# Attention scores of all head groups in fp32 from four row strips, in batches of three, with two head groups packed in a query and key tile

## The chip, the cores and the metric

One Trainium2 chip, all 8 cores, each with one sample of a batch of 8. The cores share no data. The metric is device time in microseconds of the slowest core, as a median over runs.

## The reference

The kernel is one block of an early-fusion model: tokenise an image at three scales, append text tokens, attention, and a quantised feed-forward part. Cut to what matters:

```python
h = tok(x, W0, W1, W2, Wf, ...)              # 256 image tokens of width 192 (Hilbert-ordered patches)
h = concatenate([h, txt], axis=1)            # + 128 text tokens: S = 384
n = layernorm(h)
q, k, v = (einsum('bsd,hde->bhse', n, W) + b for W, b in (q, k, v))   # 12 heads of 16
probs = softmax(einsum('bhqe,bhke->bhqk', q, k) * 0.25, axis=2)        # over the QUERY axis
h = h + einsum('bhqk,bhke->bhqe', probs, v) @ Wo + bo
h = h + ffn_quantised(layernorm(h))          # 192 -> 768 -> 192, rounded weights and activations
```

The softmax runs over queries for each key. So the kernel computes scores with keys on the partitions and 384 queries along the free axis; the sum of each row is a number per key, and it is multiplied into the values, not into the probabilities. Everything is float32 at the interface.

## The kernel before

**Shape of the work.** Every engine has one program, written out by hand; semaphores connect them. 384 tokens are T = 3 tiles of 128. 12 heads are 3 groups of 4. A *unit* is one head and one tile of keys: 3 x 3 x 4 = 36 units, in the order group, key tile, head. For each unit u: TensorE writes scores 128 x 384 in a PSUM bank (`scores(u)`, L963), VectorE takes the negative maximum over the row (`negative_max`, L640), ScalarE takes the exponential with that bias and the row's sum (L447). For each four units n: VectorE inverts the sums (`inverse_sums`, L644), POOL multiplies them into the values (`scale_values`, L355, writes `vs`), TensorE adds probabilities times `vs` to the context (`context`, L988 for groups 0 and 1, `last_context`, L998 for group 2).

**Ahead of attention.** Patches are gathered by one-hot matmuls and embedded; `tokens(t)` (L874) ends image tile t in PSUM. Then the norm: statistics and scaling on VectorE, the inverse root on POOL (`first_norm`, L311), transposes on TensorE (`turn_x`, L887), copies to `xT` on ScalarE. `query_key` (L898) projects one tile of tokens, two contraction halves, fp32; each fp32 matmul is two instructions in the trace. `values` (L906) does the same for v.

**Scores of group 0.** q and k of head j lie on partitions 32j to 32j + 15, the other 16 rows of the strip are zero, and a score is a 32-row fp32 matmul (L981) from the row strip of its head.

**Scores of groups 1 and 2.** q and k are split in three bf16 parts each: VectorE copies them to `full` (L630), takes part 0 (L634) and part 1 (L638), POOL the remainders (L351, L353). SP writes the parts to `cut` in DRAM (L280) and reads them back as stacks of six 16-row slots, `stackq` and `stackk` (L284 to L292, seven transfers per group). A score is one 96-row bf16 matmul (L985). The first score of group g waits for `stack_in[g - 1]` (L984).

**Banks and order.** Scores rotate over four banks, `SCORE_BANK = (3, 4, 7, 5)`; unit u waits for the exponential of unit u - 4 (L976). What goes between the scores is set by tables (`QK2_AFTER`, `VALUES_AFTER`, `CONTEXT_AFTER`, `PARTS_AFTER`) in the loop at L1025. The residual (L879) goes behind u = 20, `project(0)` behind u = 34. `stay_busy` (L817) adds matmuls of zeros of 512 columns; `BUSY` and `FILLED` say how many and where.

**Queues.** SP issues loads in order (L255 to L263), waits for the reciprocals of the feed-forward scales, writes them to `recrow` and issues w1f, raw1, raw2, w2f and wo (L269 to L274), then the transfers of `cut` and the stacks. POOL's order is: norms and scaling of wqkv (L343), rounding of two pieces of w1 (L347), `lower_parts` of both groups, then `vs` blocks with a rounding behind each of the blocks 1 to 5 (L369).

**Behind attention.** `project(1)` (L1014), second norm, quantised feed-forward, two stores. The change leaves this as it is.

Of the kernel before, what the change touches and what calls it, by code (L numbers as in the profile page):

```python
# [12 lines left out]
ALU = mybir.AluOpType  # L13
# [16 lines left out]
BUSY = {"start": 9, "rows": 1, "one-hot": 2, "text": 1, "scores": 1, "second norm": 8, "hidden": 1}  # L30
# [26 lines left out]
SLOTS, LOADS = 6, 7  # L57

CONTEXT_AFTER = (14, 16, 18, 22, 26, 29)
CONTEXT_READ, INV_LAG = 29, 2
# [3 lines left out]
VALUES_AFTER, VALUES_READ = (4, 5), (6, 7)  # L66

QK2_AFTER, PARTS_AFTER = (2, 3, 4), ((0, 0, 2), (5, 6, 8))

FILLED = (11, 12, 13, 15, 16)  # L70
# [9 lines left out]
C_IDENT, C_ONE = 0, 128  # L80
N_CONST = C_ONE + 1
# [4 lines left out]
A_Q0, A_QK, A_K0, A_V = 0, 128, 384, 512  # L86
# [6 lines left out]
def build(nc, a, out):  # L93
    ctx = ExitStack()
    with ctx:
# [3 lines left out]
        def sem(name):  # L99
# [49 lines left out]
        q0, k0 = sb("q0", [128, S]), sb("k0", [128, S])  # L149
        full, rest = sb("full", [128, GROUPS - 1, S]), sb("rest", [128, GROUPS - 1, S])  # L150
        parts = sb("parts", [128, GROUPS - 1, 3, S], BF16)
        stackq, stackk = (sb("stackq", [SLOTS * DH, GROUPS - 1, HEADS, S], BF16),
                          sb("stackk", [SLOTS * DH, GROUPS - 1, HEADS, S], BF16))
# [37 lines left out]
        cut = nc.dram_tensor("cut", (GROUPS - 1, 3, DH, 2, HEADS, S), BF16, kind="Internal").ap()  # L191
# [3 lines left out]
        def by_tiles(columns, n):  # L195

            return columns[:].rearrange("p (t n) -> p t n", t=T)[:, (slice(0, 3, 2), slice(1, 2))[n]]
# [15 lines left out]
        OUT = (1, 2, 0)  # L213
        V_COLS = slice(D, 2 * D)
        Q0_BANK, K0_BANK, QK_BANK = (3, 6), (4, 7), (5, 6)
        SCORE_BANK, CTX_BANK = (3, 4, 7, 5), 6
# [11 lines left out]
        wscaled_in, wrounded_in = sem("wscaled_in"), sem("wrounded_in")  # L228
# [6 lines left out]
        q0_in, k0_in, q0_read, k0_read, qk_in = sem("q0_in"), sem("k0_in"), sem("q0_read"), sem("k0_read"), sem("qk_in")  # L235
        full_in, part1_in, rest_in, part2_in, part3_in = sem("full_in"), sem("part1_in"), sem("rest_in"), sem("part2_in"), sem("part3_in")
        v_in, v_read = sem("v_in"), sem("v_read")
        cut_in = [[sem(f"cut_in{g}{part}") for part in range(3)] for g in range(1, GROUPS)]
        stack_in = [sem(f"stack_in{g}") for g in range(1, GROUPS)]
# [14 lines left out]
        def _(sp):  # L254
# [13 lines left out]
            sp.dma_start(recrow[:, HID:HID + D].rearrange("o (p m) -> (o p) m", p=LANES), recs[:, HID // LANES:]).then_inc(recrow_in, 16)  # L268
            sp.dma_start(w1f[:], a["w1f"]).then_inc(ffnw_in, 16)  # L269
# [5 lines left out]


            for g in range(GROUPS - 1):
                for part, ready in enumerate((part1_in, part2_in, part3_in)):
                    sp.wait_ge(ready, g + 1)
                    sp.dma_start(cut[g, part].rearrange("e k h n -> (k h) e n"), parts[:, g, part, :]).then_inc(cut_in[g][part], 16)  # L280
                rows = [slice(DH * first, DH * last) for first, last in ((0, 2), (2, 4), (4, 5), (5, 6), (0, 4))]
                q, k = cut[g, :, :, 0], cut[g, :, :, 1]
                sp.wait_ge(cut_in[g][0], 16)
                sp.dma_start(stackq[rows[0], g], q[0:1].broadcast_to([2, DH, HEADS, S])).then_inc(stack_in[g], 16)  # L284
                sp.dma_start(stackq[rows[2], g], q[0]).then_inc(stack_in[g], 16)
                sp.dma_start(stackk[rows[3], g], k[0]).then_inc(stack_in[g], 16)
                sp.wait_ge(cut_in[g][1], 16)
                sp.dma_start(stackk[rows[4], g], k[0:2].unsqueeze(0).broadcast_to([2, 2, DH, HEADS, S])).then_inc(stack_in[g], 16)
                sp.dma_start(stackq[rows[1], g], q[1:2].broadcast_to([2, DH, HEADS, S])).then_inc(stack_in[g], 16)
                sp.wait_ge(cut_in[g][2], 16)  # L290
                sp.dma_start(stackk[rows[2], g], k[2]).then_inc(stack_in[g], 16)
                sp.dma_start(stackq[rows[3], g], q[2]).then_inc(stack_in[g], 16)  # L292
# [7 lines left out]
        def _(pool):  # L300
# [881 lines left out]
```

## Time and profile before

| what | us |
|---|---|
| runs | 94.69, 96.26, 304.86 |
| median of the runs | 96.26 |
| the profiled execution | 95.39 |
| its slowest core's span (core 6) | 93.6 |
| spans of all cores, 0 to 7 | 87.3, 88.8, 87.7, 87.6, 86.0, 87.6, 93.6, 89.3 |
| busy on core 6: TensorE, VectorE, ScalarE, POOL | 70.7, 53.5, 41.2, 33.4 |
| moved per core | 5.57 MB |

The span runs from a core's first to its last instruction; the time holds 1.8 us around it. Times in the trace count from the start of each core's span. TensorE's clock is shown as a share of 2.4 GHz: 1.00, or 0.50 for 1.2 GHz. TensorE's ends are modelled, so a step is best read from one start to the next. In the chain of waits "issue" is time in which an engine waited for nothing that the profile shows.

### The profile page before, as it was taken

To read this page: it belongs to the slowest core of one execution; us is meant where nothing else is said; L and a number is where in the kernel's file an instruction comes from. 1 tells how busy PE (TensorE), PEld (TensorE's weight loads), DVE (VectorE), ACT (ScalarE), POOL (GpSimd) and SP (SyncE) were. 2 spreads that over 40 slices of the span, in tenths; PEclk is the share of its full clock that TensorE was granted. 3 is DMA by queue.
4 is the path that set the end of the run, shared out by engine and by line. 5 is a ranking of instruction groups with operands and counts; after the bars stand their busy time and mean duration, and the time that the engine had idled before them with its cause. 6 is when DMAs were issued, how large, how long until landed. Compare 5 with 4: busy or idle time off the path is not lost.

```text
span 93.6 us, 1750 instructions; the slowest of 8 cores (86.0 to 93.6 us)
## 1 busy us (share of the span) xinstructions
PE 70.7 (76%) x651; PEld 41.3 (44%) x651; DVE 53.5 (57%) x156; ACT 41.2 (44%) x111; POOL 33.4 (36%) x63
## 2 busy tenths in 40 slices
PE   6977999980799999996930999804979792595930
PEld 2254989840499964752200224301117460333520
DVE  2229999940360139447620689813889289449560
ACT  5079321240002344535930349940989930396000
POOL 5600004500259403303760093960741129175020
PEclk9999999999755899999655579999579999965598
DMA  0899448737200000332321042110000000000004
GB/s 11 107 228 258 96 46 222 137 52 221 91 0 7 0 0 1 88 87 87 99 87 46 17 98 63 42 50 7 0 0 0 0 7 0 0 0 0 0 0 126
DMA packets 3606, 5.57 MB, mean 59 GB/s; under 512 B 636, under 2 KB 2694, under 8 KB 3598
## 3 DMA queue, kind: packets, MB, share of 16 engines
q1 hardware_dynamic: 3406, 5.02, 22.7%
q0 software_dynamic: 192, 0.44, 1.8%
q8 instruction: 5, 0.08, 0.4%
q14 instruction: 3, 0.02, 0.1%
HBM read 4.57 MB, written 0.89 MB: 58 GB/s over the span
## 4 chain that ended last, share of the span: by engine, by line
PE 40%; DMA 24%; DVE 15%; issue 6%; ACT 6%; SPq 3%; POOL 2%; DVEq 0%; POOLq 0%
DMA stackq<-cut 10%; DMA cut<-parts 9%; PE PS L903 8%; DMA idxcol<-in_idxcol 6%; PE PS L981 5%; PE PS L800 5%; ACT probs L447 4%; PE PS L909 3%; PE PS L1075 3%; DVE negmax L642 2%; PE PS L877 2%; PE PS L820 2%; DVE probs L521 2%; DVE hhi L753 1%; PE PS L891 1%
## 5 line engine op out<-in xcount | busy, mean ns | idle before, releaser
L447 ACT ACTIVATE probs<-PS,negmax 128x384 f32<-128x384 f32 x36 | 20.7, 581 | 16.6 <-DVE negmax L642 16.3
L642 DVE TENSOR_REDUCE negmax<-PS 128x1 f32<-128x384 f32 x36 | 19.2, 549 | 14.3 <-PE PS L985 9.3
L985 PE MATMUL PS<-stackq,stackk 96*128 96x384 bf16 x24 | 7.4, 383 | 8.5 <-DMA stackq<-cut 7.8
L820 PE MATMUL PS<-const-float32-0.0 128*128 128x512 bf16 x29 | 11.8, 511 | 0.8 <-PEq L1176 0.8
L981 PE MATMUL PS<-q,k 32*128 32x384 f32 x24 | 8.6, 566 | 0.8 <-ACT probs L447 0.8
L985 PEld LDWEIGHTS PS<-stackq,stackk 96*128 96x128 bf16 x24 | 2.1, 105 | 15.1 <-ACT probs L447 5.2
L903 PEld LDWEIGHTS PS<-xT,wqkv 97*128 97x128 f32 (+1 forms) x48 | 7.2, 229 | 2.6 <-issue 2.6
L903 PE MATMUL PS<-xT,wqkv 97*128 97x128 f32 (+1 forms) x48 | 8.2, 324 | 0.0
L359 POOL TENSOR_TENSOR vs<-v,inv 128x64 f32<-128x64 f32 x9 | 2.6, 292 | 14.4 <-DVE inv L647 14.4
L309 POOL TENSOR_TENSOR rstd<-vareps,minushalf 128x1 f32<-128x1 f32 x6 | 3.3, 562 | 12.0 <-DVE vareps L569 9.2
L800 PE MATMUL PS<-tabparts,probs 128*128 128x48 bf16 x252 | 7.1, 183 | 0.1
L447 ACT ACTIVATION_READ_ACCUMULATOR probs<-PS,negmax 128x1 f32 x36 | 7.2, 199 | 0.0
L800 PEld LDWEIGHTS PS<-tabparts,probs 128*128 128x128 bf16 x252 | 6.9, 96 | 0.5 <-issue 0.2
L995 PE MATMUL PS<-probs,vs 128*32 128x384 f32 x48 | 6.7, 641 | 0.0
L820 PEld LDWEIGHTS PS<-const-float32-0.0 128*128 128x128 bf16 x29 | 3.4, 120 | 7.2 <-ACT probs L447 3.2
L394 ACT CAST probs<-PS 128x1024 bf16<-128x1024 f32 (+1 forms) x6 | 5.0, 923 | 3.2 <-PE PS L785 3.1
L351 POOL TENSOR_TENSOR rest<-full,parts 128x384 f32<-128x384 f32 x2 | 1.8, 912 | 9.6 <-DVE parts L634 9.6
L337 POOL MEMSET vs<- 128x1152 f32 x1 | 1.1, 1068 | 10.8 <-DVE probs L521 10.8
L521 DVE TENSOR_SCALAR probs<-probs,tabrow 128x1024 bf16<-128x1024 bf16 (+1 forms) x12 | 4.7, 433 | 0.0
L753 DVE TENSOR_SCALAR hhi<-probs,top 128x384 bf16<-128x384 f32 x6 | 3.4, 573 | 2.1 <-POOL probs L384 2.1
L1075 PE MATMUL PS<-w2q,hq 128*128 128x192 bf16 x18 | 3.6, 339 | 1.2 <-DVE hq L757 1.2
L981 PEld LDWEIGHTS PS<-q,k 32*128 32x128 f32 x24 | 2.9, 193 | 3.0 <-ACT probs L447 1.7
(138 smaller groups left out, 117.9 us busy)
## 6 DMA issues: line engine op xcount, KB each, us to landing
w1f<-in_w1f SPq DMA_DIRECT2D x1, 576.0 KB, 5.4
w2f<-in_w2f SPq DMA_DIRECT2D x1, 576.0 KB, 10.9
cut<-parts SPq DMA_DIRECT2D x6, 96.0 KB
wqkv<-in_wqkv SPq DMA_DIRECT2D x1, 528.0 KB
stackq<-cut SPq DMA_DIRECT2D x4, 96.0 KB
stackk<-cut SPq DMA_DIRECT2D x2, 192.0 KB
raw<-recrow SPq DMA_DIRECT2D x1, 288.0 KB, 5.2
scl<-in_scl SPq DMA_DIRECT2D x1, 202.0 KB, 5.8
```

Of the source, the lines that this page charges most:

```text
L394: nc.scalar.copy(rowbc[:, 128 * first:128 * (first + n)], PS[:, row_bank(c):row_bank(c) + 2, :].rearrange("p b n -> p (b n)")[:, 0:128 * n ...
L447: nc.scalar.activation(probs[:, u], PS[:, SCORE_BANK[u % 4], 0:S], ACT.Exp, bias=negmax[:, u:u + 1], accum_out=sums[:, u:u + 1]).then_inc( ...
L521: nc.vector.tensor_scalar(onehot[:, half, cols], rowbc[:, cols], rownumber[:, half:half + 1], None, ALU.is_equal).then_inc(onehot_in, 1)
L642: nc.vector.tensor_reduce(out=negmax[:, u:u + 1], in_=PS[:, SCORE_BANK[u % 4], 0:S], axis=AX.X, op=ALU.max, negate=True).then_inc(max_in, 1)
L753: nc.vector.tensor_scalar(hhi[:, m], rounded[:, m], ROUND, top2[:], ALU.subtract, ALU.min).then_inc(hhi_in, 1)
L800: done = mm(PS[:, pick_bank(c), ROWLEN * k:ROWLEN * (k + 1)], onehot[:, half, 128 * (first + k):128 * (first + k + 1)], tabparts[:, part, ...
L820: mm(PS[:, bank, :], zero.broadcast_to([128, 128]), zero.broadcast_to([128, 512]), start=True, stop=True)
L903: done = mm(PS[:, bank, cols], wqkv[half(k), k, first:first + 128], xT[half(k), k, cols], start=(k == 0), stop=(k == 1))
L981: done = mm(PS[:, SCORE_BANK[u % 4], 0:S], k0[rows, keys], q0[rows, :], start=True, stop=True)
L985: done = mm(PS[:, SCORE_BANK[u % 4], 0:S], stackk[:, g - 1, j, keys], stackq[:, g - 1, j, :], start=True, stop=True)
L995: done = mm(PS[PAD * j:PAD * (j + 1), CTX_BANK, 0:S], vs[:, n, j, :], probs[:, HEADS * n + j], start=(n == 0), stop=(n == 2 * T - 1))
L1075: done = mm(PS[:, OUT[t], 0:D], hq[:, m, 128 * t:128 * (t + 1)], w2q[:, m, :], start=(m == 0), stop=(m == MH - 1))
```

## The change

- **No splitting, no round trip.** `full`, `rest`, `parts`, `stackq`, `stackk`, `cut` and SP's 20 transfers are gone. Two tiles take their place: `qh` (128 x 2 x 384) and `kh` (128 x 3 x 384), fp32. The 32-row strip of head j holds head j of group 0 in its first 16 rows and head j of group 1 in its last 16. `qh[:, 0]` and `kh[:, 0]` are these packed tiles. For group 1 POOL writes `kh[:, 1]`, the same keys with the first 16 rows of each strip set to zero by a mask (`C_SECOND`), so that the packed queries meet only group 1's keys; group 0 uses 16 rows alone. Group 2 has its own tiles, padded as before, in `qh[:, 1]` and `kh[:, 2]`.
- **All 36 scores** are fp32 matmuls from a row strip.
- **Batches.** Six banks instead of four (`RING`), and three scores in a row: a batch waits once, for the exponentials of the batch before the last. What goes between now stands in tables by batch.
- **Group 2's q and k** are projected whole (`later(0)`, `later(1)`, 384 columns), behind batches 2 and 3, and read by VectorE behind maxima 9 and 12. The scale 0.25 sits in the reads of q instead of the weights.
- **Moved:** ScalarE's copy of `h` ahead of `xT 1`; `values(0)` ahead of the scores, `values(1)` behind batch 1; residual and `project(0)` behind all scores; the inverse of the sums two units later (`INV_LAG`).
- **Loads held back.** w1f and all that SP issues behind it wait for the third norm (`xn_in`).
- **Zero matmuls** at other places (`BUSY`, `FILLED`).

```diff
-BUSY = {"start": 9, "rows": 1, "one-hot": 2, "text": 1, "scores": 1, "second norm": 8, "hidden": 1}
+BUSY = {"start": 9, "rows": 1, "one-hot": 2, "patches": 2, "norm": 4, "first scores": 5, "scores": 2, "second norm": 8, "hidden": 1}
...
-CONTEXT_AFTER = (14, 16, 18, 22, 26, 29)
-CONTEXT_READ, INV_LAG = 29, 2
+RING, BATCH = 6, 3
+BATCHES = UNITS // BATCH
+CONTEXT_AFTER = (4, 5, 7, 8, 9, 10)
+FILLED = (5, 6, 6, 7, 8, 9, 10)
+CONTEXT_READ, INV_LAG = 29, 4
...
+LAST_VALUES_AFTER, LAST_VALUES_READ = 1, 2
+LATER_AFTER, LATER_READ = (2, 3), (9, 12)
...
-        SCORE_BANK, CTX_BANK = (3, 4, 7, 5), 6
+        SCORE_BANK, CTX_BANK = (0, 2, 3, 4, 7, 5), 6
...
+            sp.wait_ge(xn_in, T)
             sp.dma_start(w1f[:], a["w1f"]).then_inc(ffnw_in, 16)
...
-            first_norm(0)
-            pool.wait_ge(wqkv_in, 32)
-            for cols in (slice(A_Q0, A_QK + 64), slice(A_QK + 128, A_QK + 192)):
-                nc.gpsimd.tensor_scalar(wqkv[:, :, cols], wqkv[:, :, cols], DH ** -0.5, 0.0, ALU.mult, ALU.add).then_inc(wscaled_in, 1)
-            for n in range(1, T):
+            for n in range(T):
                 first_norm(n)
+            pool.wait_ge(const_in, 16)
+            pool.wait_ge(k0_read, 2)
+            nc.gpsimd.tensor_tensor(out=kh[:, 1], in0=kh[:, 0], in1=cst[:, C_SECOND:C_SECOND + 1].broadcast_to([128, S]), op=ALU.mult).then_inc(second_in, 1)
...
             read_x("xT 0", 0)
+            act.wait_ge(xn_in, T)
+            nc.scalar.copy(h[:, 0:2], PS[:, OUT[0]:OUT[0] + 2, 0:D]).then_inc(h_copied, 1)
             read_x("xT 1", 1)
             read_q0(0)
             read_q0(1)
-            nc.scalar.copy(h[:, 0:2], PS[:, OUT[0]:OUT[0] + 2, 0:D]).then_inc(h_copied, 1)
+            read_values(0)
...
+            def read_later(n):
+                dve.wait_ge(later_in, n + 1)
+                if n == 0:
+                    nc.vector.tensor_scalar(qh[:, 1], PS[:, LATER_BANK[n], 0:S], DH ** -0.5, None, ALU.mult).then_inc(later_read, 1)
+                else:
+                    nc.vector.tensor_copy(kh[:, 2], PS[:, LATER_BANK[n], 0:S]).then_inc(later_read, 1)
...
+            def later(n):
+                if n == 1:
+                    pe.wait_ge(v_read, 2)
+                query_key(LATER_BANK[n], (A_Q, A_K)[n][1], slice(0, T)).then_inc(later_in, 1)
...
             fuse()
+            stay_busy("patches", 3)
             turn_patches(0)
...
+            stay_busy("norm", 2)
+            turn_x("xT 0", 0, 2)
...
+                if u >= RING and u % BATCH == 0:
+                    pe.wait_ge(exp_in, u - RING + BATCH)
+                if u == HEADS * T:
+                    pe.wait_ge(second_in, 1)
+                if u == 2 * HEADS * T:
+                    pe.wait_ge(later_read, 2)
+                rows = slice(PAD * j, PAD * j + (DH if g == 0 else PAD))
+                mm(PS[:, SCORE_BANK[u % RING], 0:S], kh[rows, g, keys], qh[rows, g // 2, :], start=True, stop=True).then_inc(scores_in, 1)
...
+            for b in range(BATCHES):
+                for u in range(BATCH * b, BATCH * (b + 1)):
+                    scores(u)
+                if b in LATER_AFTER:
+                    later(LATER_AFTER.index(b))
+                if b == LAST_VALUES_AFTER:
+                    values(1)
+                    stay_busy("first scores", CTX_BANK)
+                if b in CONTEXT_AFTER:
+                    context(CONTEXT_AFTER.index(b))
+                for _ in range(FILLED.count(b)):
+                    pe.wait_ge(later_read, 2)
+                    stay_busy("scores", LATER_BANK[1])
+            residual()
+            project(0)
```

How the order on TensorE moves from the last transposes to the first scores. L891 transposes, L909 values, L903 projections of q and k, L981 scores of group 0. Before:

```order
L903 MATMUL PS<-xT,wqkv 128x128 x6
L860 MATMUL PS<-scl,onescol 128x8
L891 MATMUL PS<-cst,xn 96x128 x2
L909 MATMUL PS<-wqkv,xT 128x192 x2
L891 MATMUL PS<-cst,xn 96x128 x2
L903 MATMUL PS<-xT,wqkv 128x128 x8
L981 MATMUL PS<-q,k 128x384
```

Now, with L865 for L903, L853 for L891, L871 for L909, L953 for the scores and L781 for matmuls of zeros:

```order
L865 MATMUL PS<-xT,wqkv 128x128 x4
L821 MATMUL PS<-scl,onescol 128x8
L781 MATMUL PS<-const-float32-0.0 128x512 x4
L853 MATMUL PS<-cst,xn 96x128 x2
L871 MATMUL PS<-wqkv,xT 128x192 x2
L853 MATMUL PS<-cst,xn 96x128 x2
L865 MATMUL PS<-xT,wqkv 128x128 x8
L871 MATMUL PS<-wqkv,xT 128x192 x2
L953 MATMUL PS<-qh,kh 128x384 x6
```

Two projections left the row of six, four zero matmuls and one pair of value matmuls came in, and six scores stand in a row where one stood.

TensorE between the contexts, in the second half of the scores. Before (L985 scores of groups 1 and 2, L995 context, L1021 output projection, L1009 last context):

```order
L985 MATMUL PS<-stackq,stackk 128x384 x4
L995 MATMUL PS<-probs,vs 32x384 x4
L985 MATMUL PS<-stackq,stackk 128x384 x3
L995 MATMUL PS<-probs,vs 32x384 x4
L985 MATMUL PS<-stackq,stackk 128x384 x5
L1021 MATMUL PS<-wo,ctxT 128x192 x3
L985 MATMUL PS<-stackq,stackk 128x384
L1009 MATMUL PS<-probs,vs 32x128 x36
```

Now (L961 context, L847 residual, L987 output projection, L975 last context):

```order
L953 MATMUL PS<-qh,kh 128x384 x3
L961 MATMUL PS<-probs,vs 32x384 x4
L781 MATMUL PS<-const-float32-0.0 128x512 x2
L953 MATMUL PS<-qh,kh 128x384 x3
L847 MATMUL PS<-h,cst 128x192 x3
L987 MATMUL PS<-wo,ctxT 128x192 x3
L975 MATMUL PS<-probs,vs 32x128 x36
```

The residual and the first half of the output projection moved behind the last score, and every batch carries two zero matmuls.

VectorE at the same change, where the splitting was. Before (L630 copy to `full`, L634 and L638 parts):

```order
L642 TENSOR_REDUCE negmax<-PS 128x1
L630 COPY full<-PS 128x384
L634 CAST parts<-full 128x384
L642 TENSOR_REDUCE negmax<-PS 128x1 x2
L638 CAST parts<-rest 128x384
L642 TENSOR_REDUCE negmax<-PS 128x1 x3
```

Now (L605 maximum, L610 inverse of the sums, L599 and L601 reads of group 2's q and k):

```order
L605 TENSOR_REDUCE negmax<-PS 128x1 x8
L610 RECIPROCAL inv<-sums 128x4
L605 TENSOR_REDUCE negmax<-PS 128x1
L614 TENSOR_REDUCE asums<-colsums 128x1
L605 TENSOR_REDUCE negmax<-PS 128x1
L599 TENSOR_SCALAR qh<-PS 128x384
```

Eight maxima stand in a row, and of six copies and casts two reads are left, later in the row.

## Rows read from the trace of the kernel before

**Rows 1.** Cores: us from first to last instruction, mean granted clock.

```profile
core 2: 87.7 us, clock 0.825
...
core 6: 93.6 us, clock 0.849
```

**Rows 2.** The chain that ended last on core 6, in time: start us, us, what.

```profile
21.14 2.74 issue
...
33.13 0.84 PE PS L981 x2
...
35.06 0.84 PE PS L981 x4
...
39.50 0.66 PE PS L909 x4
...
43.57 8.44 DMA cut<-parts
...
55.33 8.95 DMA stackq<-cut
...
69.76 3.47 ACT probs L447 x12
```

**Rows 3.** Core 2 by source line: ns min/median/max, first and last start in us.

```profile
L981 PE MATMUL PS<-q,k x24: 481/842/1005, 27.2 to 44.0; 32*128 32x384 f32 x24
...
L447 ACT ACTIVATE probs<-PS,negmax x36: 571/580/609, 28.7 to 66.0; 128x384 f32<-128x384 f32 x36
...
L1021 PE MATMUL PS<-wo,ctxT x12: 324/326/402, 64.0 to 69.1; 128*128 128x192 f32 x12
```

**Rows 4.** Core 6, the group-0 scores by source line.

```profile
L981 PE MATMUL PS<-q,k x24: 481/585/1004, 33.1 to 46.3; 32*128 32x384 f32 x24
```

**Rows 5.** DMA queues of core 6 from 20 to 24 us: packets, MB, share.

```profile
q8 instruction: 1, 0.02, 1.4%
```

**Rows 6.** The same of core 4 from 16 to 20 us.

```profile
q8 instruction: 1, 0.02, 2.4%
```

**Rows 7.** The page: DMA issues, KB, median us from issue to landing.

```profile
w1f<-in_w1f SPq DMA_DIRECT2D x1, 576.0 KB, 5.4
w2f<-in_w2f SPq DMA_DIRECT2D x1, 576.0 KB, 10.9
```

**Rows 8.** Timeline of core 6: start us, us, engine, line.

```profile
27.43 0.99 POOL L321 TENSOR_TENSOR w1f<-w1f,raw 96x384 f32<-96x384 f32 x1
...
31.24 0.51 POOL L326 TENSOR_SCALAR w1r<-w1f 96x384 bf16<-96x384 f32 x1
...
54.03 1.00 DVE L657 TENSOR_SCALAR scale<-scl,means 128x6 f32<-128x6 f32 x1
...
56.94 0.85 PE L995 MATMUL PS<-probs,vs 128*32 128x384 f32 x8
...
57.72 0.50 PE L985 MATMUL PS<-stackq,stackk 96*128 96x384 bf16 x2
...
69.07 1.49 DVE L642 TENSOR_REDUCE negmax<-PS 128x1 f32<-128x384 f32 x3 [0.30 <-PE PS L985]
```

**Rows 9.** Timeline of core 4: zero matmuls at 2.4 GHz.

```profile
67.79 1.69 PE L820 MATMUL PS<-const-float32-0.0 128*128 128x512 bf16 x7
```

**Rows 10.** The chain of core 2 in time, where its granted clock was 0.50.

```profile
34.96 1.57 PE PS L981 x2
...
38.12 1.63 PE PS L981 x8
...
58.24 1.44 PE PS L995 x8
```

**Rows 11.** Windows of core 6: stretch, PE busy, granted clock, DMA share, GB/s.

```profile
33.00:43.00 10.00, 10.00 (x50) 1.00 0.18 46
56.00:60.00 4.00, 4.00 (x36) 1.00 0.22 59
```

**Rows 12.** The same columns, core 4.

```profile
32.00:48.00 16.00, 14.19 (x40) 0.50 0.33 77
```

More of the change, by code:

```diff
@@ L148, in build @@
         wqkv = sb("wqkv", [DC + 1, 2, N_QKV])
[L149 to L153, printed above, removed]
+        qh, kh = sb("qh", [128, 2, S]), sb("kh", [128, GROUPS, S])
         v = sb("v", [128, T, D])
@@ L195, in by_tiles @@
         def by_tiles(columns, n):
-            return columns[:].rearrange("p (t n) -> p t n", t=T)[:, (slice(0, 3, 2), slice(1, 2))[n]]
+            return columns.rearrange("p (t n) -> p t n", t=T)[:, (slice(0, 3, 2), slice(1, 2))[n]]
         def turned(t):
@@ L274, in _ @@
             sp.dma_start(wo[:], a["wo"]).then_inc(wo_in, 16)
[L277 to L292, printed above, removed]
             for k, tiles in enumerate(PARTS):
@@ L879, in residual @@
             def residual():
-                pe.wait_ge(h_copied, 1)
                 pe.wait_ge(text_in, 16)
-                pe.wait_ge(v_read, 2)
-                for t in range(T):
+                pe.wait_ge(later_read, 2)
+                for t in (1, 0, 2):
+                    if t != 1:
+                        pe.wait_ge(exp_in, UNITS - RING + 1 + SCORE_BANK.index(OUT[t]))
                     mm(PS[:, OUT[t], 0:D], ident, h[:, t], start=True, stop=False)
@@ L908, in values @@
                 for k in range(2):
-                    done = mm(PS[:, OUT[t], V_COLS], xT[half(k), k, 128 * t:128 * (t + 1)], wqkv[half(k), k, A_V:A_V + D], start=(k == 0), stop=(k == 1))
+                    done = mm(PS[:, V_BANK[t], V_FIRST[t]:V_FIRST[t] + D], xT[half(k), k, 128 * t:128 * (t + 1)], wqkv[half(k), k, A_V:A_V + D], start=(k == 0), stop=(k == 1))
                 done.then_inc(v_in, 1)
+            def later(n):
+                if n == 1:
+                    pe.wait_ge(v_read, 2)
+                query_key(LATER_BANK[n], (A_Q, A_K)[n][1], slice(0, T)).then_inc(later_in, 1)
             stay_busy("start", 7)
@@ L1023, in project @@
                         done.then_inc(out_in, 1)
-            for u in range(UNITS):
-                scores(u)
-                if u == 0:
-                    query_key(QK_BANK[0], A_QK, 0)
-                    query_key(QK_BANK[0], A_QK, 1).then_inc(qk_in, 1)
-                if u in QK2_AFTER:
-                    done = query_key(QK_BANK[1], A_QK + 128, QK2_AFTER.index(u))
-                    if u == QK2_AFTER[-1]:
-                        done.then_inc(qk_in, 1)
-                if u in VALUES_AFTER:
-                    pe.wait_ge(h_copied, 1)
-                    values(VALUES_AFTER.index(u))
-                if u == 20:
-                    residual()
-                if u == UNITS - 2:
-                    project(0)
-                for n in range(2 * T):
-                    if u == CONTEXT_AFTER[n]:
-                        context(n)
+            for b in range(BATCHES):
[9 more added lines that the diff above has]
+                for _ in range(FILLED.count(b)):
+                    pe.wait_ge(later_read, 2)
+                    stay_busy("scores", LATER_BANK[1])
+            residual()
+            project(0)
             for n in range(2 * T, BLOCK_COUNT):
```

127 lines of the change are left out of this document (45 added, 82 removed).

## The prediction

> **What bounds the kernel now.** I read the core comparison first, then the chain of waits that ended last, then single lines on two cores, the transfers, the timeline, and the granted clock by stretch. The reader should see four things.
>
> First, the time is that of one unlucky core. Core 6 spans 93.6 us, core 2 87.7 [rows 1]. The profiled execution took 95.39 us, 1.8 more than its slowest span; the median of the three runs is 96.26, so 0.9% above it.
>
> Second, core 6's chain holds 2.74 us of "issue" at 21.14 [rows 2], in the middle of the token matmuls: TensorE waited for nothing that a semaphore shows. Core 6 starts its scores at 33.1, core 2 at 27.2 [rows 3, 4], 5.9 us apart. The queue that carries instructions moved a 0.02 MB block of code between 20 and 24 us on core 6, and between 16 and 20 us on core 4 [rows 5, 6]. So on core 6 the code came late, in a stretch in which the feed-forward weights were under way: w2f lands 10.9 us after its issue, w1f 5.4 [rows 7], and SP issues both as soon as the reciprocals are written, ahead of the token matmuls.
>
> Third, attention. Two round trips stand in the chain, 8.44 us from writing `cut` and 8.95 us until `stackq` is filled [rows 2]. From the first score to the last start of a projection core 2 needs 69.1 - 27.2 = 41.9 us [rows 3].
>
> Fourth, the engines could do it faster. Six exponentials in a row take 3.47 us, 0.58 each [rows 2]; three maxima take 1.49, 0.5 each [rows 8]. 36 times 0.58 is 20.9 us: half of the stage is waiting.
>
> **The start, up to the first score: +1.8 us.** The base is a core without a late block in the slower half, core 2: 27.2 us. A zero matmul of 512 columns costs 1.69/7, some 0.23 us in a row [rows 9]. The two behind `fuse` push the patch transposes by about 0.3, as 0.1 of idle time covers them. The four ahead of `xT 0` cost 0.9; the text tile's query_key for groups 1 and 2 goes from there, four passes of 128 columns, 0.45 by the rate of L909's four of 192 (0.66 [rows 2]): net +0.4. ScalarE's copy of `h` now stands ahead of `xT 1` and its 0.45 us count. `values(0)` stands ahead of the scores: 0.66. Sum 1.8; bounds 0.9 (the zero matmuls wholly in idle time) and 2.4. First score at 29.0. The removed POOL scaling of wqkv and the moved attention scale cost nothing here: the scale rides on copies that exist.
>
> **One batch at 2.4 GHz.** A group-0 score is two passes. One score takes 0.84 us until the next instruction, and two scores in different row strips take 0.84 together [rows 2], at a granted clock of 1.00 [rows 11]; at 0.50 one takes 1.57 and four take 1.63 [rows 10]. So I take 0.84 for the three scores of a batch; the bounds are 0.66, their bare columns, and 3 x 0.84 = 2.5, one after another. Scores of groups 1 and 2 get the same form, so they cost as those of group 0. A context block takes 57.72 - 56.94 = 0.78 [rows 8, 11]; at 0.50 it takes 1.44 [rows 10]. Two zero matmuls are 0.46. A full batch is 0.84 + 0.78 + 0.46 = 2.08 us of TensorE, against 3 x 0.58 = 1.73 of ScalarE and 1.5 of VectorE plus its small operations. TensorE paces the later batches. (The 0.84 against the 0.66 that 768 columns take at L909's rate is a cost of changing from strips to the whole array. The Trainium skill, TensorEngine Tiling (Array Packing), Tiling Modes, says that a change of tiling mode drains TensorE, and this change switches twice per batch. By that rule the 0.84 stays; without it a batch would be 1.78 and five of them 1.5 us cheaper. The trace agrees with the rule.)
>
> **The stage, batch by batch, from the first score at 0.** Each batch b waits for the exponentials of batch b-2.
> - Batches 0 and 1: 2 x 0.84 + `values(1)` 0.66 + five zero matmuls 1.15 = 3.5. The exponentials of batch 0 end at 0.95 + 0.5 + 1.73 = 3.2. Batch 2 at 3.5.
> - Batches 2 and 3 each carry `later` (four passes of 384 columns, 2 x 0.66 = 1.32): 2 x 2.16. Batch 4 at 7.8.
> - Batch 4: 0.84 + 0.78. VectorE's two reads of `later`, 0.5 each, sit in front of maxima 10 and 13, so the exponentials of batch 3 end near 9.4. Batch 5 at 9.4.
> - Batch 5: 2.08. Batch 6 at 11.5: scores and four zero matmuls, 1.76. Here VectorE also does scale1 at 1.00 us [rows 8] and scale2 (about 0.4), and the exponentials of batch 5 end only at 14.5. Batch 7 at 14.5.
> - Batches 7 to 10: 4 x 2.08 = 8.3. Batch 11 at 22.8.
> - Behind batch 11: scores 0.84, residual (waits for exponential 32, so ends at +2.1), project(0) 1.0, two last contexts 0.7 each. The last exponential starts at +2.9. On core 2 the last projection starts 69.1 - 66.0 = 3.1 after the last exponential [rows 3]; the work moved behind the scores makes TensorE 0.4 late. Together 6.4.
>
> Sum 29.2 us against 41.9. The round trips, POOL's and VectorE's splitting and 14 of SP's transfers are gone; what is late next is TensorE.
>
> **Loads held back.** w1f is issued when the third norm is done, which the transposes of `xT 0`, `xT 1`, the projections and `values(0)` put some 4 us ahead of the first score, near 25 us; raw1 goes behind it. Landing 5.4 later [rows 7] gives 30.5; with 10.9 it gives 36. POOL then rounds two pieces (31.24 + 0.51 - 27.43 = 4.3 us [rows 8]) before the first `vs`; I take 35 us. The first context wants it at 29.0 + 7.8 + 0.84 = 37.6. So the wait is covered by 2.6 us; at the other end it costs 2.8. Queued behind it on POOL are all later `vs` blocks, and on TensorE all later scores. In return nothing but the small loads is under way when the early code blocks come. The next block's transfer may meet these loads, but its instructions are used more than 10 us later.
>
> **Sum.** 29.0 + 29.2 = 58.2. Core 2 needs 87.7 - 69.1 = 18.6 from there to its end [rows 1, 3]; nothing there is changed. 76.8 + 1.8 around the span = 78.6 us.
>
> **Rivals.**
> 1. Drains vanish, the exponentials pace. Nine batches at 1.75 plus 1 us for VectorE replace 9.4 to 22.8 and more: -2.5, 76.1 us. For it: six exponentials without a gap [rows 2]. Against: the 0.84 stands in every score row. (The Trainium skill, TensorEngine Tiling (Array Packing), PSUM Bottleneck, says that a TensorE sped up by tiling may leave the reading of PSUM as the bound; by it this case would be the one.)
> 2. The loads land late: context(0) waits 2.8, 81.4 us. For it: w2f's 10.9. Against: the traffic it shared is gone by then.
> 3. A block of code is late on some core all the same: +5.9 as between cores 6 and 2, 84.5 us. Against: the loads now start after that block.
> 4. The other side, slower: the clock falls and TensorE cannot keep up. Core 4 ran from 32 to 48 us at 0.50, 1.2 GHz, with TensorE busy 14.2 of 16 us on small-strip scores and copies of the projections [rows 12]. At 0.50 the stage is 6.8 + 8.4 + 3.0 + 5 x (1.57 + 1.44 + 0.92) + 3.4 + 10.2 = 51.5 us (the context and score steps from rows 10, the rest doubled): 22.3 more, 100.9 us. It decides from four fifths of the stage on; below that it eats only part of the gain. Against: three strips, whole-array contexts and zero matmuls in every batch are denser work than what core 4 did before and during its low stretch; core 6 stayed at 1.00 from 33 to 43 us with the same scores [rows 11].
> 5. The change doesn't do what it says: the three scores don't run side by side. 12 x 1.7 = 20 us less some slack, about 97 us. Against: rows 2 and 10 show two and four together.
>
> **How the numbers follow.** Forecast 0.58, rival 1 0.10, rival 2 0.14, rival 3 0.12, rival 4 0.04 (0.03 of it beyond 2%), rival 5 0.02. The forecast's own spread is 76.5 to 81 by the bounds of the start and of the batch. The range goes down to 75.8 for rival 1 and up to 85.0 for rivals 2 and 3. Faster by over 2% (what a measurement of this kernel can tell) 0.94, same 0.03, slower 0.03.
>
> **What would show it right or wrong.** Right: the slowest core within 2.5 us of the median one, no "issue" gap in the token matmuls, code blocks landing by 19 us; first score at 28 to 29.5; maxima of a batch starting 0.95 after its scores; batches 7 to 10 at 2.1 us each with TensorE as what ScalarE indirectly waits for; no wait for `vs` at the first context; granted clock 1.00 through the scores. Wrong: stretches at 0.50 inside the scores, a wait of the first context for POOL's rounding, batch steps over 2.4 us, or one core again 4 us behind.

## The result, and the profile after

The changed kernel takes 77.18 us (median of 4 runs, 77.05 to 77.3), the kernel before 96.0 beside it (median of 4, 94.69 to 304.86). The ratio is 0.8105, with a 95% interval from 0.8023 to 0.8187. Ratios leave out the runs in which a half of the chip was in its slower state, so they differ a little from the quotient of the medians, which are over all runs. A second set of runs on another chip gave 77.09 against 96.35, ratio 0.8048 (0.797 to 0.8126). The forecast was 78.6 us, range 75.8 to 85.0.

The profiled execution took 77.28 us, 1.8 more than its slowest span. The core comparison, to be read against [rows 1]:

```profile
core 3: 75.5 us, clock 0.972
...
core 6: 73.2 us, clock 0.970
```

The cores now lie 2.3 us apart, where core 6 stood 5.9 us behind core 2. Core 3 by source line, against [rows 3, 4] (ns min/median/max, first and last start in us; L953 are all scores, two passes each, L415 the exponentials, L987 the output projection):

```profile
L953 PE MATMUL PS<-qh,kh x72: 481/481/585, 28.3 to 51.6; 32*128 32x384 f32 x48, 16*128 16x384 f32 x24
...
L415 ACT ACTIVATE probs<-PS,negmax x36: 573/582/634, 29.8 to 54.2; 128x384 f32<-128x384 f32 x36
...
L987 PE MATMUL PS<-wo,ctxT x12: 326/326/401, 53.1 to 57.4; 128*128 128x192 f32 x12
```

These three rows and the spans split the gain. The slowest core of before had its first score at 33.1 us, its last projection at 75.7 and its end at 93.6; core 3 has 28.3, 57.4 and 75.5. The start gives 4.8 us, the stage 42.6 - 29.1 = 13.5, the rest -0.2: together 18.1. Over all cores the stage took 41.1 to 44.5 us before and takes 29.1 to 29.2 now, on core 2 29.5. The chain of waits of core 3, in time (start us, us, what), against [rows 2]:

```profile
28.36 1.49 PE PS L953 x12
...
31.79 0.85 PE PS L953 x6
...
42.29 0.92 PE PS L953 x6
43.21 0.78 PE PS L961 x8
44.00 0.54 PE PS L781 x2
44.54 0.85 PE PS L953 x6
...
48.67 1.30 DVE w1q L637
50.47 0.68 ACT probs L415 x2
```

No DMA is left in the stage on this core. It is TensorE, batch after batch: three scores (x6) in 0.85 until the context starts, a context in 0.78, two zero matmuls in 0.54, 2.17 us in all. One VectorE operation, the clip of w1 (L637), breaks the row once. On core 2 alone the first context waited for a DMA all the same: for 0.53 us TensorE stood at 36.79 us for POOL's first `vs`, which came behind two roundings that had waited for the load of `raw` until 32.1. The granted clock of core 3, by stretch (PE busy, PEclk, DMA share, GB/s):

```profile
28.00:36.00 8.00, 8.00 (x44) 1.00 0.43 148
...
44.00:52.00 8.00, 7.86 (x56) 1.00 0.00 1
```

It is at 2.4 GHz all through the stage, on all eight cores; in [rows 12] it was at 0.50 for 16 us. Last, the loads, against [rows 7]:

```profile
w1f<-in_w1f SPq DMA_DIRECT2D x1, 576.0 KB, 4.6
w2f<-in_w2f SPq DMA_DIRECT2D x1, 576.0 KB, 7.4
...
raw<-recrow SPq DMA_DIRECT2D x1, 288.0 KB, 6.3
```

### The profile page after: what moved, and what is told of

The parts are those of the page before. It is cut to its first block, busy times and chain, and to the rows that moved or that the text cites. A ratio compares the mean times of both kernels' runs of the same rounds, so it can differ in the third digit from the quotient of the medians.

```text
span 75.5 us, 1778 instructions; the slowest of 8 cores (73.2 to 75.5 us)
## 1 busy us (share of the span) xinstructions
PE 64.3 (85%) x679; PEld 37.8 (50%) x679; DVE 51.5 (68%) x152; ACT 40.6 (54%) x111; POOL 29.8 (40%) x58
## 4 chain that ended last, share of the span: by engine, by line
PE 68%; DVE 17%; ACT 6%; POOL 2%; issue 2%; DVEq 0%
PE PS L781 14%; PE PS L953 11%; PE PS L761 8%; PE PS L865 8%; DVE negmax L605 4%; ACT probs L358 4%; PE PS L1037 3%; PE PS L871 3%; PE PS L975 3%; DVE hhi L714 3%; PE PS L746 2%; PE PS L961 2%; PE PS L987 2%; ACT probs L415 2%; DVE w1q L637 2%
## 5 line engine op out<-in xcount | busy, mean ns | idle before, releaser
L415 ACT ACTIVATE probs<-PS,negmax 128x384 f32<-128x384 f32 x36 | 20.6, 591 | 4.0 <-DVE negmax L605 3.7
L605 DVE TENSOR_REDUCE negmax<-PS 128x1 f32<-128x384 f32 x36 | 18.4, 544 | 4.0 <-PE PS L953 3.8
L781 PE MATMUL PS<-const-float32-0.0 128*128 128x512 bf16 x49 | 16.2, 448 | 0.8 <-PEq L1135 0.8
L953 PE MATMUL PS<-qh,kh 32*128 32x384 f32 (+1 forms) x72 | 10.8, 530 | 0.3
L781 PEld LDWEIGHTS PS<-const-float32-0.0 128*128 128x128 bf16 x49 | 4.7, 111 | 8.6 <-issue 6.9
L415 ACT ACTIVATION_READ_ACCUMULATOR probs<-PS,negmax 128x1 f32 x36 | 7.7, 213 | 0.0
L953 PEld LDWEIGHTS PS<-qh,kh 32*128 32x128 f32 (+1 forms) x72 | 3.9, 183 | 5.5 <-ACT probs L415 3.9
L865 PE MATMUL PS<-xT,wqkv 97*128 97x128 f32 (+3 forms) x32 | 6.2, 337 | 0.0
L961 PE MATMUL PS<-probs,vs 128*32 128x384 f32 x48 | 5.1, 498 | 0.0
L865 PEld LDWEIGHTS PS<-xT,wqkv 97*128 97x128 f32 (+1 forms) x32 | 4.2, 190 | 1.8 <-issue 1.3
L295 POOL TENSOR_TENSOR w1f<-w1f,raw 96x384 f32<-96x384 f32 x4 | 4.0, 994 | 2.4 <-DMA raw<-recrow 2.4
L746 PE MATMUL PS<-rowb,blkident 128*128 128x128 bf16 x42 | 3.7, 247 | 1.2 <-ACT probs L358 1.2
L746 PEld LDWEIGHTS PS<-rowb,blkident 128*128 128x128 bf16 x42 | 3.1, 114 | 2.2 <-ACT probs L358 1.7
```

What stands on the lines that cost most here:

```text
L415: nc.scalar.activation(probs[:, u], PS[:, SCORE_BANK[u % RING], 0:S], ACT.Exp, bias=negmax[:, u:u + 1], accum_out=sums[:, u:u + 1]).then_i ...
L605: nc.vector.tensor_reduce(out=negmax[:, u:u + 1], in_=PS[:, SCORE_BANK[u % RING], 0:S], axis=AX.X, op=ALU.max, negate=True).then_inc(max_i ...
L746: done = mm(PS[:, row_bank(c) + k // 4, 128 * (k % 4):128 * (k % 4 + 1)], blkident[:, first + k:first + k + 1].broadcast_to([128, 128]), r ...
L781: mm(PS[:, bank, :], zero.broadcast_to([128, 128]), zero.broadcast_to([128, 512]), start=True, stop=True)
L865: done = mm(PS[:, bank, cols], wqkv[half(k), k, first:first + 128], xT[half(k), k, cols], start=(k == 0), stop=(k == 1))
L953: mm(PS[:, SCORE_BANK[u % RING], 0:S], kh[rows, g, keys], qh[rows, g // 2, :], start=True, stop=True).then_inc(scores_in, 1)
```

## The experiments

Twelve further runs followed. Each asks for one part: the early loads, the trips, the strips, the zero matmuls, the size of the batch, and a late VectorE operation.

### Loads held back, in the kernel before

```diff
+            sp.wait_ge(xn_in, T)
             sp.dma_start(w1f[:], a["w1f"]).then_inc(ffnw_in, 16)
```

POOL's rounding of w1 goes behind `lower_parts`, so that it doesn't hold up the splitting.

> The kernel before with one idea of the change alone: SP waits for the third norm before it issues w1f and what follows, and POOL rounds the first two pieces of w1 behind the splitting instead of ahead of it (else it would wait there for the loads). Theory (the slowest core of before pays for a block of code that came behind the weights): the second code block lands by 16 us on every core, no gap of issue in the token matmuls, the slowest core within 3 us of the median core, spans up to 89.5, time 90 to 91.5 us. Rival (core 6 was late for another reason, or by chance in one execution): the time stays at 95 to 96.

Measured 94.32 us (93.4 to 94.99), beside 95.0 (93.08 to 96.89) of the kernel before: at most a small gain, and 2.8 us more than the upper end of what was expected. The late code block is gone, but two cores started their scores only at 31.9 us and two at 30; on these four, and on no other, the granted clock fell ahead of the scores. Core 1 by windows (PE busy, granted clock, DMA share, GB/s):

```profile
18.00:20.00 2.00, 2.00 (x33) 1.00 0.02 4
20.00:22.00 2.00, 1.75 (x7) 0.55 0.00 0
22.00:24.00 2.00, 2.00 (x5) 0.50 0.03 8
```

The clock fell at 20.2 us, behind the one-hot stage, amid single small matmuls of the token stage. So this run found a second cause for a late core, one that my reasons lacked.

### Early loads, in the changed kernel

```diff
-            sp.wait_ge(xn_in, T)
             sp.dma_start(w1f[:], a["w1f"]).then_inc(ffnw_in, 16)
```

> The changed kernel with the weights issued early again, as before (SP's wait for the third norm taken out). Theory: the second code block lands at 16.5 to 21.5 us instead of 14 to 15.5, on some core too late for the token matmuls; the slowest core of an execution 2 to 6 us behind the median core, time 79 to 83 us. Rival (holding back does nothing): within 0.5 us of 77.2, or 0.3 faster because POOL's first rounding no longer waits for raw1.

Measured 82.28 us (81.49 to 82.87), 5.1 more by the medians, 4.3 by the quickest run. Six cores span 75.4 to 76.2 us, cores 1 and 5 80.1 and 81.1. The timeline of core 5 (start us, us; L832 transposes patches) and its windows:

```profile
19.92 0.49 PE L827 MATMUL PS<-z,interp 80*128 80x192 f32 x2
22.25 0.45 PE L832 MATMUL PS<-cst,patches 128*49 128x128 f32 x1 [1.83 <-issue]
```

```profile
16.00:20.00 4.00, 4.00 (x66) 1.00 0.87 169
20.00:24.00 4.00, 2.17 (x7) 0.75 0.49 131
24.00:28.00 4.00, 4.00 (x16) 0.50 0.01 2
```

The gap itself is 1.83 us. Behind it the clock stands at 0.50 until 32 us, so core 5 starts its scores at 34.3 us, the undisturbed ones at 28.1 to 28.8: 5.5 to 6.2 us for a gap of 1.8. Its stage is 29.1 us as anywhere. The block of code moves at 19.5 to 20 us on cores 1 and 5, at 18 to 19.5 on the six cores without a gap, which keep a clock of 1.00 up to their scores. In the changed kernel it moves between 14 and 16 us on every core, on core 3 with nothing else under way. So the late block and the low clock behind it are the slowest core's 4 to 5 us. Core 6 of the kernel before shows the same behind its gap of 2.74 us [rows 2, 5]; its windows:

```profile
20.00:28.00 8.00, 5.26 (x20) 0.78 0.40 102
28.00:36.00 8.00, 8.00 (x46) 0.80 0.01 2
```

### No zero matmuls ahead of the norms, in the changed kernel

```diff
-BUSY = {..., "patches": 2, "norm": 4, ...}
+BUSY = {..., "patches": 0, "norm": 0, ...}
```

> The changed kernel without the six zero matmuls ahead of the patch transposes and of xT 0. My theory, from the held-back run of the kernel before, whose clock fell at 20.4 us on two cores where these zeros are missing: the clock falls near 20 us on some cores, the projections and transposes there take double, the first score is 1 to 4 us late on those cores (29.3 to 32 against 28.3), and the first batches run at 0.50: 78.5 to 82 us. The rival: the zeros only fill the time of the queue, the fall in that run had another reason, and the clock stays at 1.00; then the first score comes 0.3 to 0.5 us earlier: 76.8 us.

Measured 79.89 us (78.58 to 81.07), 2.8 more by the medians, 1.5 to 1.6 by the two quickest runs. The cores fall in two kinds. Four of them start their scores at 26.5 to 27.6 us and end at 73.3 to 74.4. The others start at 29.8 to 30.4 and end at 76.8 to 77.1. Core 0 by windows:

```profile
20.00:22.00 2.00, 1.95 (x10) 1.00 0.00 0
22.00:24.00 2.00, 2.00 (x11) 0.68 0.03 8
24.00:26.00 2.00, 2.00 (x10) 0.50 0.13 12
```

From the last matmul of `fuse` to the first score an undisturbed core takes 8.34 us here and 9.03 with the zeros; core 0 takes 11.4. So the six zeros cost an undisturbed core 0.7 us and save the slowest one 1.5 to 2.8.

### No zero matmuls among the scores

```diff
-BUSY = {..., "first scores": 5, ...}
-FILLED = (5, 6, 6, 7, 8, 9, 10)
+BUSY = {..., "first scores": 0, ...}
+FILLED = ()
```

> The changed kernel without the zero matmuls among the scores (two in each of batches 5 to 10, five behind values(1)). My theory: TensorE paces batches 7 to 10 at 2.17 us each, of which 0.54 are zeros; without them ScalarE paces them at 1.75 to 1.8, so the stage gives back 7 x 0.4 = 2 to 2.5 us, as long as the clock stays at 1.00: 75 us. The clock theory (rival 4 of the prediction): TensorE then is busy about 1.65 of 1.8 us in every batch, and if the zeros are what keeps the clock up, it falls to 0.50 inside the stage, batches take 0.92/0.5 + 1.44 = 3 us and more, and the time is 82 to 90 us, with stretches at 0.50 in the windows of the scores.

Measured 81.83 us (81.46 to 82.2), ratio to before 0.8528 (0.842 to 0.8636): 4.7 more than with the zeros (4.4 by the quickest run), although TensorE has 19 matmuls less to do. The clock theory holds: the clock falls in the stage on every core, for 10 to 17 us, and the stage takes 31.3 to 33.6 us. Core 4 by windows, then its timeline:

```profile
30.00:33.00 3.00, 2.02 (x9) 0.81 0.94 300
33.00:36.00 3.00, 3.00 (x9) 0.50 0.07 27
...
44.00:48.00 4.00, 4.00 (x20) 0.50 0.02 4
```

```profile
42.17 1.66 PE L953 MATMUL PS<-qh,kh 32*128 32x384 f32 x6
43.76 1.51 PE L961 MATMUL PS<-probs,vs 128*32 128x384 f32 x8
...
49.32 0.92 PE L953 MATMUL PS<-qh,kh 32*128 32x384 f32 x6
...
51.00 0.92 PE L953 MATMUL PS<-qh,kh 32*128 32x384 f32 x6
```

The first wait of TensorE for the exponentials (0.98 us at 30) stood where the five zeros behind `values(1)` had been; the clock fell behind it. At 0.50 a batch takes 3.03 us. When the clock had come back, a batch took 51.00 - 49.32 = 1.68, so my 1.75 to 1.8 for a batch without zeros was close, and worth nothing.

### One zero instead of two, and the clip earlier

```diff
-CLIP_AFTER = (28, 32)
+CLIP_AFTER = (26, 32)
```

```diff
-BUSY = {..., "scores": 2, ...}
+BUSY = {..., "scores": 1, ...}
```

> The changed kernel with the clip of the rounded w1 on VectorE two maxima earlier (behind maximum 26, not 28), where VectorE idles 0.7 us and POOL rounds nothing. My theory: the clip took 1.38 us because it ran beside a POOL operation, and maximum 29 and its exponential came 1.06 us late; earlier, it takes 0.6 us in idle time, and batch 11 and the end of the stage come 0.5 to 1.0 us sooner: 76.4 us. The rival: TensorE's batch step sets batch 11 anyway, and nothing moves: 77.2 us.

> The changed kernel with the clip earlier, and one zero matmul instead of two in each of batches 5 to 10 (two in batch 6). My theory: batches 7 to 10 take 2.17 - 0.27 = 1.9 us each, still paced by TensorE, so the stage is 1.0 to 1.5 us shorter than with the clip earlier alone, and enough zeros are left to hold the clock at 1.00: 75.5 us. The rival, from the run without any zeros among the scores, where every core fell to 0.50 near 33 us: one is too few, the clock falls on some cores, and the time is 77.5 to 81.

The clip alone: 76.76 us (76.67 to 77.58) beside 77.09 (77.05 to 77.18) of the changed kernel on the same chip. The medians are 0.33 us apart, less than expected, and the ranges overlap. Both with one zero: 76.73 (75.73 to 76.95). Its stage is 28.0 to 28.1 us on every core, 0.8 us shorter than with the clip alone, and the clock stays at 1.00 in it. The time didn't follow. On cores 0 and 3, the slowest with 74.9, the clock fell near 60.6 us in the feed-forward. Core 0:

```profile
60.00:62.00 2.00, 0.91 (x6) 0.68 0.00 0
62.00:64.00 2.00, 1.99 (x7) 0.50 0.00 0
```

From its last projection core 0 took 18.6 us to the end. With the clip alone, core 1, which starts its scores as late (28.3), kept 1.00 until 68 us and took 17.5. What the stage gave, the tail took on the slowest cores. Whether this comes from the missing zeros wasn't tried.

### All scores from one strip, in the changed kernel

```diff
-                rows = slice(PAD * j, PAD * j + (DH if g == 0 else PAD))
+                rows = slice(0, DH if g == 0 else PAD)
```

> The changed kernel with all scores computed from the first row strip (the heads of a group all get head 0's strip), so that no two scores can run side by side. Theory (three scores share one step of 0.84 us because they lie in different strips): a batch takes three steps, 2.2 to 2.5 us, 1.4 to 1.7 more; 12 batches, with some slack in batches 0 to 6, give 14 to 19 us more: 91 to 96 us. Rival (TensorE is not what paces the batches): under 82 us.

Measured 125.55 us, in a single run. The timeline of core 2, and its windows:

```profile
27.74 4.13 PE L953 MATMUL PS<-qh,kh 16*128 16x384 f32 x12
31.81 1.20 PE L871 MATMUL PS<-wqkv,xT 97*128 97x192 f32 x4
...
38.99 4.10 PE L953 MATMUL PS<-qh,kh 16*128 16x384 f32 x6
```

```profile
33.00:39.00 6.00, 5.78 (x16) 0.77 0.05 15
39.00:60.00 21.00, 20.67 (x43) 0.50 0.00 1
```

Six scores from one strip take 31.81 - 27.74 = 4.07 us, from different strips 1.49. The expectation counted this alone, 14 to 19 us; but TensorE's clock fell to 0.50 for some 3 us behind the first six scores, and from 39 us on it stood at 0.50 until all scores were done, which nearly doubled everything else. The strips side by side are the condition of the change in both ways.

### Batches of two

```diff
-RING, BATCH = 6, 3
+RING, BATCH = 4, 2
-        SCORE_BANK, CTX_BANK = (0, 2, 3, 4, 7, 5), 6
+        SCORE_BANK, CTX_BANK = (0, 2, 7, 5), 6
```

The tables by batch are converted so that everything stands behind the same units, rounded up to a pair.

> The changed kernel with batches of two scores in a ring of four banks instead of three in six; contexts, zeros, values and group 2's projections behind the same units as before, rounded up to a pair. My theory: two strips side by side take 0.84 us as three do, so 18 pairs cost 15.1 us of TensorE where 12 batches cost 10.1, and with four banks a pair waits for exponentials that are only four units back; six units take 3 x 0.84 + 2 x (0.78 + 0.54) = 5.2 us against 2 x 2.17 = 4.3. The stage from the first score to the last projection grows from 29.1 to 33 to 34.5 us, and the time is 81 to 82.5 us. The rival: the batch size matters little, since ScalarE's 36 exponentials of 0.58 us have slack, and what the change gained came from the trips and the clock: 77.5 to 78.5 us.

Measured 90.14 us (90.06 to 92.98): 13 more, where I expected 4 to 5. Core 6 was hit least; its stage is 38.4 us, those of cores 0 and 2 42.4. Timeline of core 6:

```profile
43.21 0.92 PE L953 MATMUL PS<-qh,kh 32*128 32x384 f32 x4 [1.07 <-ACT probs L415]
...
50.36 1.57 PE L953 MATMUL PS<-qh,kh 32*128 32x384 f32 x8
```

Two scores do cost 0.85 as three do, and four, two pairs in a row, cost 1.50, as much as six in two batches. What I missed is the waiting: with four banks TensorE waited for exponentials 4.2 us in this stage, up to 1.3 at once, where core 3 with six banks waits some 0.4 us in all, ahead of batches 6 and 11. And behind the first waits the clock fell on every core; core 2 ran at 0.50 from 36 to 44 us. How much belongs to two banks fewer and how much to two scores instead of three, this run doesn't split.

### The trips, in the kernel before

A first try left the trips out and filled the stacks with a constant at the start, on POOL:

> The kernel before without the round trip: SP neither writes cut nor reads the stacks, POOL fills both stacks with a constant early, and all else stays, the splitting on VectorE and POOL too. Groups 1 and 2 get constant scores. Theory (of the 12.6 us between the stages of before and after, the waits for the stacks are the larger part): the stage from the first score to the last start of a projection goes from 41.9 to about 34 us, the time to 87 to 90 us with the weights' early loads still there. Rival (the low clock in the scores of group 0 and the one-by-one scores are the larger part): the stage stays above 38, the time above 92.

Measured 95.89 us (91.37 to 98.84), and the time tells little of the trips, since the fill put the start 5 to 7 us back. The stage tells more: without trips it took 34.6 to 34.7 us on three cores, near the expected 34, and 38.8 to 38.9 on the other five, against 41.1 to 44.5 before. VectorE on core 2, and POOL beside it:

```profile
3.31 5.90 DVE L482 TENSOR_SCALAR rowb<-rowf 42x128 bf16<-42x128 f32 x1
...
3.84 2.69 POOL L318 MEMSET stackq<- 96x3072 bf16 x1
6.44 2.69 POOL L319 MEMSET stackk<- 96x3072 bf16 x1
```

The same operation takes 0.22 us in the kernel before with loads held back, where POOL is idle by then. The second try has one small slot instead, filled later, and two runs to compare: the kernel before with loads held back and the changed kernel's six zeros ahead of the norms, and the same without the trips.

```diff
+            stay_busy("patches", 3)
             turn_patches(0)
...
+            stay_busy("norm", 6)
             turn_x("xT 0", 0, 2)
```

> The kernel before with two parts of the change alone: the feed-forward loads held back, and the six zero matmuls ahead of the patch transposes and of xT 0. My theory: with the early loads gone the code comes in time, and with the zeros the clock stays at 1.00 through the norms, so every core starts its scores at 27 to 28.5 us, no core is more than 2 us behind, and the trips and the old order of the scores cost what they did, 41 to 42 us: 28 + 41.5 + 18.6 + 1.8 = 90 us (88.5 to 91.5), where the loads held back alone measured 94.3. The rival, that the zeros matter only inside the changed order: the clock falls at 20 us on some cores as it did there, and the time stays at 93.5 to 95.

> The same, and SP's twenty transfers of cut and the stacks left out. Scores of groups 1 and 2 read one small constant slot instead, so the output leaves out their true scores; the splitting on VectorE and POOL, the 96-row bf16 scores, the four banks and the order stay. My theory: the trips cost the stage 6 to 8 us, it needs 34 to 35.5 from the first score to the last projection, and the time is 83 us (82 to 85). What is left to the changed kernel's 77.1 is then the batches, the splitting and the moved work, about 5 us. The rival: the trips lay beside splitting and exponentials that had to be done anyway, the stage stays over 38 us, and the time is 87 to 90.

With the trips: 94.35 us (94.16 to 94.64), ratio 0.9753 (0.9683 to 0.9822). The start is as expected, the first scores come at 27.2 to 28.1 us on all eight cores, clock 1.00. But the stage takes 45.0 to 46.4 us on every core, not 41 to 42, and the time misses the expected 88.5 to 91.5. The chain of core 0:

```profile
30.32 5.61 DMA cut<-parts
...
39.84 8.60 DMA cut<-parts
...
52.71 8.23 DMA stackq<-cut
```

The held loads now run beside the first trip (DMA share 0.73 to 0.81 from 24 to 32 us on this core, 0.03 to 0.09 in the kernel before), and a third transfer, 5.61 us, entered the chain on six of eight cores. So in the kernel before, holding the loads back seems to move the collision. This is argued and not isolated: core 7 of the kernel before, with early loads and a clock of 1.00 up to 36 us, also needed 44.5 us for its stage, with one transfer of 9.37 us, so part of the longer stage may be that a quicker TensorE reaches the same trip earlier and waits.

Without the trips: 88.27 us (88.01 to 89.04), ratio 0.9135 (0.9045 to 0.9225), 6.1 less. The stage takes 36.5 to 37.1 us on cores 1 and 4, 38 on four others, 40.8 and 40.9 on cores 2 and 7. Those two set the time; they were at 0.50 from 36 to 52 us, core 1 at 0.82 and 0.75. So the trips were worth 5 to 9 us to this version, but the expected 34 to 35.5 wasn't reached on any core. What is left to the changed kernel's 29.1 is 7.4 to 12 us. Batches, banks and clock are in it, as the pairs show, and the splitting on VectorE and POOL, which this version still does; no run divides it among them.

### The changed kernel again

> The changed kernel itself, as the base of the three runs beside it: 77.2 us (76.9 to 77.6) by the runs made so far.

Measured 77.09 us (77.05 to 77.18). On this execution the first scores come at 27.6 to 28.3 us.

## Why the prediction was right, and where not

**The time** came out 1.4 us under the forecast, with the sign and the main mechanism as foretold: no core far behind, TensorE pacing the batches, clock at 1.00. On core 3 the start came 0.7 us under the sum (28.3 for 29.0), the stage 0.1 and the tail 0.5.

**The start: +1.8 was mis-sized, it is +1.1 to 1.2.** From the last matmul of `fuse` to the first score core 2 took 27.16 - 19.23 = 7.93 us before, and takes 27.23 - 18.07 = 9.16 now, core 3 9.04. ScalarE's copy of `h`, counted 0.45, cost nothing: core 3's transposes of `xT 1` start at 25.53 and the projections follow at 25.75 without a wait. The two zeros ahead of the patches cost 0.05 to 0.2, not 0.3: `z` came as late as it did. The net +0.4 for the norm and 0.66 for `values(0)` are what it measured.

**A batch: 2.08 predicted, 2.17 measured.** Scores 0.85 against 0.84, the zeros 0.27 each against 0.23. Three scores between other work took 0.85, six without anything between them 1.49. So three more scores cost 0.64, about their bare 0.66, and 0.21 a batch is left for changing from strips to the whole array and back. (The Trainium skill, TensorEngine Tiling (Array Packing), Key Properties, says that changing the mode drains TensorE. The trace agrees. Of the 0.30 a batch that the prediction laid on it, 1.78 against 2.08, 0.18 was on the scores, and 0.21 shows there; no run shows two contexts in a row, so what of a context's 0.78 belongs to it stays open.)

**The stage: 29.2 predicted, 29.1 measured, by errors that cancel.** That it agrees so well is luck. Relative to the first score, batches 5, 6 and 7 came at 9.7, 12.1 and 14.0 (predicted 9.4, 11.5, 14.5), batch 11 at 22.9 (22.8). `later` took 1.49, not 1.32. Batch 7 was to wait for exponentials behind scale1 at 1.00 us; scale1 took 0.22, and that wait didn't come. The batches of 2.17 took the gain back. The clip, not in the sum at all, took 1.38 and held exponential 29 up by 1.06 us, of which 0.2 reached batch 11. Core 3:

```profile
39.54 0.22 DVE L620 TENSOR_SCALAR scale<-scl,means 128x6 f32<-128x6 f32 x1
...
48.59 1.38 DVE L637 TENSOR_SCALAR w1q<-w1r 96x1536 bf16<-96x1536 bf16 x1
...
48.56 1.00 POOL L295 TENSOR_TENSOR w2f<-w2f,raw 128x384 f32<-128x384 f32 x1
...
50.47 0.58 ACT L415 ACTIVATE probs<-PS,negmax 128x384 f32<-128x384 f32 x1 [1.06 <-DVE negmax L605]
```

Both durations have one cause, treated in the last section: how long POOL still works beside them.

**Loads held back: right in the changed kernel.** The run with early loads gave 82.28 against 77.18. The first context's condition had 1.5 us of slack on core 3, not 2.6: the sum let POOL start when w1f lands, but its first rounding also reads `raw`, which landed 6.3 us after its issue. The rounding started at 31.45, the first `vs` at 35.75, the first context at 37.25. On core 2 there was no slack: its first context waited 0.53 us, which the prediction had named as a sign of being wrong. Core 2's scores start early (27.2), so this didn't reach the time. That SP's wait alone, put into the kernel before, gave nothing is a point the prediction doesn't hold: it laid core 6's 5.9 us on the code block only. The block is the trigger; of the 5.9 us the gap itself is 2.7, the clock behind it makes the rest, and the clock can fall there without a block, too.

**The round trips: right in direction, too simple.** The prediction put the 42 against 29 us down to trips, splitting and transfers. All 20 of SP's transfers are gone, not 14, which changes nothing in the sum. Trips out alone left 36.5 to 40.9, and how the rest divides between splitting, batches, banks and clock stays open.

**The zero matmuls** stand in the sum as a cost, 0.46 a batch and 1.15 behind `values(1)`. As a cost that is right. The runs show what they buy: 4.4 to 4.7 us among the scores, 1.5 to 2.8 ahead of the norms. The forecast rests on them, and its sum names no price for leaving them out. Rival 4 named the clock and took the zeros as the reason against it, at a chance of 0.04 with them in place; without them it happens, on all eight cores. Its price of 22.3 us was for a whole stage at 0.50; here 10 to 17 us of it were, and the stage was 2 to 4.5 us longer.

**Rivals.** Rival 1 (exponentials pace) didn't come: TensorE did. Rivals 3 and 5 didn't come, and rival 2 only as core 2's 0.53 us. Early loads show what 3 would have cost, 4.3 to 5.1 us for its 5.9; one strip shows 5 at 125.55 us, far over its 97, since the clock fell too.

**The tail: 18.6 predicted, 18.1 measured.**

## What to carry to other kernels

Before a transfer is held back, look at what it will then run beside: the same wait was worth 4 to 5 us in one of these kernels and at most 0.7 in the other. Six matmuls of zeros on the path cost 0.7 us and returned 1.5 to 2.8, nineteen among the scores returned over 4, but only a run without them tells, and the granted clock by stretch on every core is the view that shows it. Batches of scores in different strips pay twice, in columns and in banks: going from three scores and six banks to two and four cost more here than leaving the DRAM round trips out had gained.

## What was not expected of the hardware

**Some VectorE operations stand still while POOL works.** The clip took 1.38 us beside POOL's 1.00 us operation and ended 0.4 after it; the same clip two maxima earlier took 0.85, beside a POOL operation of 0.51 that started 0.08 before it:

```profile
46.80 0.85 DVE L637 TENSOR_SCALAR w1q<-w1r 96x1536 bf16<-96x1536 bf16 x1
...
46.72 0.51 POOL L298 TENSOR_SCALAR w2f<-w2f 128x384 f32<-128x384 f32 x1
```

Each time some 0.4 us are left over behind POOL's end. The 5.90 us of L482 end 0.1 behind the two POOL fills, though it began 0.5 us ahead of the first of them. Scale1 took 1.00 us in the kernel before [rows 8], where it began with a POOL operation of 0.99, and 0.22 now, where it began 0.19 before the end of one. A maximum, which reads PSUM, kept 0.56 beside a POOL operation of 0.51 (core 3, at 47.58). (The Trainium skill, SBUF — State Buffer, SBUF: two separate sides, says that VectorE, in its two-port modes or with two SBUF inputs, and GpSimd share a pair of ports as an exclusive lock, which whoever starts first holds for the whole instruction. By that rule a collision costs what is left of POOL's instruction, not a share of speed; the trace agrees, with 1.00 + 0.4, 0.5 + 0.4 and scale1's two durations.) L482 is not explained by who started first: shorter POOL instructions ran when it began, and that these held it too is not shown. So a duration from the trace of before holds only for what stood beside it.

**A short stop can cost more than itself.** A gap of 1.83 us in TensorE's instructions was followed by 10 us at 1.2 GHz and made 5.5 to 6.2. In the run without zeros core 4's wait near 30 us, 0.98 us long, was followed by 0.50 from 33 to 48 us. A stop isn't needed, and doesn't always do it: without the zeros ahead of the norms the clock fell at some 22.7 us on core 0 with no wait over 0.26 us ahead of it, while core 2 of the kernel before had the same wait, 0.25 us, and kept 1.00 up to its scores.
